# The middle state addition of a two-way token scan, and small products of the outer tokens, on GpSimd; new order on ScalarE and TensorE

## The edit

The added states of token pair 3 are no longer written by VectorE: ScalarE copies the second way's state into the free place of dec (keep_late), and GpSimd adds it to hs at the end of its slot (add_late). VectorE's chain has 15 operations in place of 16. The outer tokens' products of C and B (shares) go to GpSimd, for both halves of a tile at once, with only their sum on VectorE, and they are added by one matmul with a doubled identity in place of two. The orders of ScalarE's and TensorE's work in a slot are changed.

```diff
@@ -388,6 +393,9 @@
                 buf, s = (T.buf, (v - 1) // 2) if v else (1 - T.buf, 1)
                 par = (v + 1) % 2
+                pool.wait_ge(added, T.at(4, v + 1))
+                pool.wait_ge(chain, T.at(4 * OPS, OPS * v + OPS))
                 for r in range(4):
                     ns = slice(4 * r, 4 * r + 4)
                     part = hs[:, par, :, :].rearrange("p t (n d) -> p t n d", d=D)[:, :, ns, :]
@@ -402,25 +410,49 @@
                     tt(pair(g[:, h, :, :], p).rearrange("p t (n d) -> p t n d", d=D), u_rep, b_rep,
                        ALU.mult).then_inc(g_done, 1)
+            def add_late(T, v):
+                par = v % 2
+                pool.wait_ge(late, T.at(4, v + 1))
+                to = pair(hs[:, par, :, :], 3)
+                tt(to, to, pair(dec[:, par, :, :], 3), ALU.add).then_inc(added, 1)
+            def share(buf):
+                outer = bc_t[:, buf, :, 0:2, :]
+                tt(cb_mul[:], outer[:, :, :, 0:N], outer[:, :, :, N:2 * N], ALU.mult).then_inc(cb_mult, 1)
+            def shares(T):
+                pool.wait_ge(cb_sum, T.at(1, 1))
+                pool.wait_ge(y_done, T.at(4, 2))
+                for s in range(2):
+                    tt(cb_du[:, s, :, :, :], du_t[:, T.buf, s, :, 0:2, :],
+                       cb[:, s, :].unsqueeze(1).unsqueeze(3).to_broadcast([P, HALVES, 2, D]), ALU.mult).then_inc(cb_ok, 1)
             def slot(T, v):
-                pool.wait_ge(chain, T.at(4 * OPS, OPS * v + OPS))
-                if not (T.first and v == 0):
+                if T.first and v == 0:
+                    pool.wait_ge(chain, T.at(4 * OPS, OPS * v + OPS))
+                else:
                     times_c(T, v)
                 if not (T.last and v == 3):
                     if v == 3:
                         pool.wait_ge(misc_free, T.use("dut1") + 2)
+                        share(1 - T.buf)
                     inputs(*following(T, v))
+                if v == 0:
+                    shares(T)
+                add_late(T, v)
             def one_image(image):
                 T = lead_of(image)
                 pool.wait_ge(misc_free, T.use("dut1") + 2)
+                share(0)
                 inputs(0, 0, 0)
                 walk(pool, image, slot)
-                T = tail_of(image)
-                pool.wait_ge(chain, T.at(4 * OPS, OPS))
-                times_c(T, 0)
+                times_c(tail_of(image), 0)
+            pool.sem_inc(added, 1)
...
@@ -505,8 +537,7 @@
                 for n in range(4 * r, 4 * r + 4):
                     i = mm(yh, ident[:], hs[:, par, :, n * D:(n + 1) * D], start=n == 0, stop=n == N - 1)
                     if n == 0:
-                        for _ in range(2):
-                            mm(yh[:, 0:2 * D], ident[:], cb_du[:, s, h, :, :], start=False, stop=False)
+                        mm(yh[:, 0:2 * D], twice[:], cb_du[:, s, h, :, :], start=False, stop=False)
...
@@ -526,40 +557,48 @@
                 behind = not (T.first and v == 0)
                 if v == 3 and ahead:
                     pe.wait_ge(delta_ok, T.at(1, 2))
+                if ahead:
+                    exponents(T, v + 1, *following(T, v), 0)
+                    exponents(T, v + 1, *following(T, v), 1)
+                if v == 0 and not T.last:
+                    pe.wait_ge(x_in[nb], T.at(8, 16 if nb else 24))
+                    inner(T, nb, 0)
                 if behind:
                     before_sums(T, v)
-                for r in range(5):
-                    if ahead and r < 4:
-                        exponents(T, v + 1, *following(T, v), r)
-                    if behind and r > 0:
-                        sums(T, v, r - 1)
-                    if not T.last:
-                        if (v, r) == (0, 2):
-                            pe.wait_ge(x_in[nb], T.at(8, 16 if nb else 24))
-                            inner(T, nb, 0)
-                        if (v, r) == (0, 3):
-                            inner(T, nb, 1)
-                        if (v, r) == (0, 4):
-                            step_sizes(T, nb)
-                            step_sizes_out(T, 0)
-                    if (v, r) == (0, 4) and not T.first:
-                        turn_y(T, v, 1)
-                    if (v, r) == (1, 2) and not T.first:
-                        outputs(T)
-                    if not T.last:
-                        if (v, r) == (1, 3):
-                            step_sizes_out(T, 1)
-                        if (v, r) == (2, 2):
-                            b_and_c(T, nb)
-                        if (v, r) == (2, 4):
-                            pe.wait_ge(delta_ok, T.at(1, 2))
-                            turn_du(T, 0)
-                            turn_du(T, 1)
-                    if (v, r) == (2, 4):
-                        turn_y(T, v, 0)
-                    if (v, r) == (3, 4) and not T.last:
+                    sums(T, v, 0)
+                if v == 0 and not T.last:
+                    inner(T, nb, 1)
+                if v == 1 and not T.first:
+                    outputs(T)
+                if v == 2 and not T.last:
+                    b_and_c(T, nb)
+                if ahead:
+                    exponents(T, v + 1, *following(T, v), 2)
+                if behind:
+                    sums(T, v, 1)
+                if v == 0 and not T.last:
+                    step_sizes(T, nb)
+                if v == 1 and not T.last:
+                    step_sizes_out(T, 1)
+                if ahead:
+                    exponents(T, v + 1, *following(T, v), 3)
+                if behind:
+                    sums(T, v, 2)
+                    sums(T, v, 3)
+                if not T.last:
+                    if v == 0:
+                        step_sizes_out(T, 0)
+                    if v == 2:
+                        pe.wait_ge(delta_ok, T.at(1, 2))
+                        turn_du(T, 0)
+                        turn_du(T, 1)
+                    if v == 3:
                         gates(T, nb, 0)
                         gates(T, nb, 1)
+                if v == 0 and not T.first:
+                    turn_y(T, v, 1)
+                if v == 2:
+                    turn_y(T, v, 0)
...
@@ -858,13 +897,16 @@
                 if r == 0:
                     act.wait_ge(chain, T.at(4 * OPS, OPS * more))
+                if r == 2:
+                    act.wait_ge(added, T.at(4, more))
                 fn(pair(dec[:, more % 2, :, :], ROUNDS[r]), p_dec[:], ACT.Exp).then_inc(exp_done, 1)
...
                 act.wait_ge(g_done, T.at(16, 4 * more + 1))
-                act.wait_ge(chain, T.at(4 * OPS, OPS * more + 13))
+                act.wait_ge(chain, T.at(4 * OPS, OPS * more + 12))
...
+            def keep_late(T, v):
+                par = v % 2
+                act.wait_ge(chain, T.at(4 * OPS, OPS * v + OPS + 9))
+                fn(pair(dec[:, par, :, :], 3), p_du[:, 2 * par:2 * par + 2, :], ACT.Identity).then_inc(late, 1)
             def slot(T, v):
                 nb = 1 - T.buf
                 ahead = not (T.last and v == 3)
-                for r in range(3):
-                    if ahead:
-                        exponents(T, v + 1, r)
-                    keep(T, v, r + 1)
-                if not T.last:
-                    if v == 0:
-                        inner(T, nb, 0)
-                        inner(T, nb, 1)
-                    if v == 2:
-                        b_and_c(T, nb)
+                if ahead:
+                    exponents(T, v + 1, 0)
+                    exponents(T, v + 1, 1)
+                keep(T, v, 1)
+                if v == 0 and not T.last:
+                    inner(T, nb, 0)
                 if v == 1 and not T.first:
                     outputs(T)
+                keep(T, v, 2)
+                if v == 0 and not T.last:
+                    inner(T, nb, 1)
                 if v == 1 and not T.last:
                     soft_in(T, nb, 1)
+                if v == 2 and not T.last:
+                    b_and_c(T, nb)
+                keep(T, v, 3)
+                if v == 0 and not T.last:
+                    step_sizes(T)
+                if ahead:
+                    exponents(T, v + 1, 2)
+                if v != 2:
+                    keep_late(T, v)
                 if ahead:
                     exponents(T, v + 1, 3)
-                if v == 0 and not T.last:
-                    step_sizes(T)
                 if v == 2 or v == 0 and not T.first:
                     sums_out(T, v)
+                if v == 2:
+                    keep_late(T, v)
+                    if not T.last:
+                        turn_du(T, nb, 0)
+                if v == 0 and not T.last:
+                    soft_in(T, nb, 0)
+                if ahead:
+                    first_inputs(T, v + 1)
                 if not T.last:
-                    if v == 0:
-                        soft_in(T, nb, 0)
                     if v == 1:
                         softplus(T, 1)
```

(58 more changed lines are left out.)

## The computation

```python
def _forward(x, ...):                       # x: 4 images of 256 channels, 64 x 64 pixels
    xf = x as (pixels, TOK=8 tokens, 32)
    xp, z = split(xf @ W_in)
    xs = concat([xp, xp[:, ::-1]])          # both ways through the 8 tokens
    dts, Bs, Cs = split(xs @ W_x)           # 16 states
    delta = softplus(dts @ W_dt + b_dt + b_dt)
    def step(hst, (d_t, u_t, B_t, C_t)):
        hst = exp(d_t * A) * hst + (d_t * u_t) * B_t
        y_t = sum over the states of hst * C_t
    ys = scan(step) + xs * Ds
    y = (ys of one way + ys of the other, reversed) * gelu(z)
    y = group_norm(y @ W_out); x = x + y
# layer 1: two dynamic snake convolution blocks on the result, x + h
```

## Where the time went without the edit

| what | us |
|---|---|
| median time | 9513.96 |
| time of the profiled execution | 9514.73 |
| its span | 9512.9 |
| DVE busy, whole span | 7065.1 (74%) |
| PE busy, whole span | 7699.4 (81%) |
| POOL busy, whole span | 3852.1 (40%) |
| ACT busy, whole span | 3878.0 (41%) |
| 100 to 1500 us (layer 0): PE, DVE, ACT, POOL busy of 1400 | 1074.63, 1240.50, 698.06, 810.79 |
| 1700 to 2378 us (layer 1): PE, DVE busy of 678 | 630.14, 306.36 |

### Profiler output for the unedited kernel

One profiled execution on the slowest core, in us unless ns is written; L12 is line 12 of the kernel. 1 busy time (PEld: TensorE's weight loads), 2 busy tenths in 40 slices (PEclk: granted clock), 3 DMA queues, 4 the chain that ended last, 5 costly groups with the idle time before them and its releaser, 6 DMA issues. The chain is left out here.

```text
span 9512.9 us, 79836 instructions
## 1 busy us (share of the span) xinstructions
PE 7699.4 (81%) x23600; PEld 4112.1 (43%) x23600; DVE 7065.1 (74%) x7230; ACT 3878.0 (41%) x4771; POOL 3852.1 (40%) x2054
## 2 busy tenths in 40 slices
PE   6777777799777777779977777777997777777899
PEld 3444444344344444434434444443443444444344
DVE  6888889742798888974278888897427988988741
ACT  4455444112544544411255454441124554554112
POOL 4655556000465555600046555560004655665000
PEclk7787787899778778789977877788997887887999
DMA  0000000000000000000000000000000000000000
GB/s 9 4 2 2 2 4 0 32 8 16 7 4 2 2 2 4 0 32 8 16 7 4 2 2 3 3 0 32 8 16 7 4 2 2 3 2 0 32 8 18
DMA packets 30923, 75.39 MB, mean 8 GB/s; under 512 B 3024, under 2 KB 20312, under 8 KB 28632
## 3 DMA queue, kind: packets, MB, share of 16 engines
q1 hardware_dynamic: 30680, 72.72, 2.1%
HBM read 55.94 MB, written 16.78 MB: 8 GB/s over the span
## 5 line engine op out<-in xcount | busy, mean ns | idle before, releaser
L395 POOL TENSOR_TENSOR arena<-arena 128x1024 f32<-128x1024 f32 x1024 | 1930.9, 1917 | 2754.5 <-DVE arena L1232 2754.5
L402 POOL TENSOR_TENSOR arena<-arena 128x1024 f32<-128x1024 f32 x1024 | 1923.2, 1909 | 2203.7 <-ACT arena L840 2203.7
L506 PE MATMUL p_y<-arena,ident 128*128 128x256 f32 x8192 | 2387.8, 438 | 59.5 <-POOL arena L395 59.5
L496 PE MATMUL p_dec<-amat,arena 32*128 32x512 f32 x4096 | 1499.9, 816 | 1129.0 <-ACT arena L861 1129.0
L506 PEld LDWEIGHTS p_y<-arena,ident 128*128 128x128 f32 x8192 | 1693.4, 219 | 1093.2 <-issue 793.7
L861 ACT ACTIVATE arena<-p_dec 128x1024 f32<-128x1024 f32 x1024 | 1046.5, 1022 | 819.4 <-PE p_dec L496 639.5
L496 PEld LDWEIGHTS p_dec<-amat,arena 32*128 32x128 f32 x4096 | 384.2, 229 | 1769.2 <-ACT arena L861 1469.5
L1404 DVE TENSOR_TENSOR arena<-arena,img 128x512 f32<-128x512 f32 x64 | 44.1, 692 | 735.8 <-ACT arena L1026 735.8
L877 ACT ACTIVATE arena<-p_du 128x1024 f32<-128x1024 f32 x256 | 262.2, 1024 | 781.1 <-DVE p_du L1200 781.1
L1218 DVE TENSOR_TENSOR arena<-arena,p_du 128x1024 f32<-128x1024 f32 x256 | 312.5, 1221 | 306.3 <-ACT arena L883 303.7
L697 PE MATMUL p_dec<-arena 128*128 (+1 forms) x1152 | 500.9, 592 | 3.4 <-ACT arena L1000 2.6
(11 more groups left out here) (165 smaller groups left out, 12393.0 us busy)
## 6 DMA issues: line engine op xcount, KB each, us to landing
xt<-in_x SPq DMA_DIRECT2D x64, 256.0 KB, 2.7
arena<-in_x SPq DMA_DIRECT2D x4, 4096.0 KB, 19.8
out<-arena SPq DMA_DIRECT2D x32, 512.0 KB, 2.8
arena<-in_block SPq DMA_DIRECT2D x4, 3280.0 KB, 10.5
arena<-in_block SPq DMA_DIRECT2D x4, 1920.0 KB, 7.5
c_off<-in_off SPq DMA_DIRECT2D x1, 288.0 KB
w_in_x<-in_W_in_x SPq DMA_DIRECT2D x1, 128.0 KB
w_in_z<-in_W_in_z SPq DMA_DIRECT2D x1, 128.0 KB
```

The lines of the kernel that those rows point to most:

```text
L395: tt(part, part, c_rep, ALU.mult).then_inc(w_ready, 1)
L402: tt(pair(g[:, h, :, :], p).rearrange("p t (n d) -> p t n d", d=D), u_rep, b_rep, ALU.mult).then_inc(g_done, 1)
L496: i = mm(p_dec[:, n, :], delta[buf][ch, h, at:at + PX], amat[ch, h, :, :], start=True, stop=True)
L506: i = mm(yh, ident[:], hs[:, par, :, n * D:(n + 1) * D], start=n == 0, stop=n == N - 1)
```

## On the chip

The kernel now needs 1.6% more time.

The changed kernel takes 9667.75 us (median of 4 runs, 9662.76 to 9671.32), the kernel before 9513.93 us: a ratio of 1.0162, interval 1.0144 to 1.0179. It is slower by 154 us, where 230 us less were forecast.

The account below looks back on a forecast made before the run. VectorE, busy 1240.50 of 1400 us in layer 0, was taken as the bound. Per tile 16.8 us go and 13.2 come back, net 3.6; over 64 tiles 230 us less, so 9284 us, range 9060 to 9450.

Parts of the forecast that it names:

- 10.1 us of work per tile: VectorE, each tile: four additions, 4.9 us, and most of the small products, some 5.2 us, would go.
- GpSimd had room: Layer 0: GpSimd, busy 811 of 1400 us, was said to have room for the added work.
- The third slot's wait behind softplus: Third slot: softplus, ending some 3 us later, delays two Exps and the first copy; though the slot begins earlier, 5.5 us.
- The second slot's waits behind the evictions: Second slot: the third copy stands behind the step sizes' evictions on ScalarE, costing 5 us a tile.
- the charge for what the new order gives back: ScalarE's and TensorE's new order: 13.2 us a tile lost again, from the first copy, step sizes' evictions and softplus.
- the 6.7 us of old waits: VectorE's waits for the third copy and the next slot's first input, 8.9 and 4.4 us in two tiles, would go.
- 0.9 us for the first copy: First copy, now behind the second Exp on ScalarE: VectorE waits 0.9 us in each of three slots.
- The rival for a slower kernel: Softplus tail: five VectorE operations wait for GpSimd, 1.3 us each, 6.5 us a tile, 9700 us; chance of slower 0.12.

## Afterwards

### Why the prediction was wrong

**The main cause.** The kernel became 154 us slower because the change put ScalarE's copies of the running states, which VectorE's chain waits for, behind other work in the same in-order queue. (A tile of 256 pixels is worked in four slots, and a slot now has four such copies.) In the first slot of a tile this work is the gates' evictions with two table loads, the Exps, and evictions that wait for TensorE; in the second the outputs' and step sizes' evictions, which wait for TensorE; in the third all of softplus. VectorE's waits for copies rose from 304 to 1154 us. With ScalarE's instructions alone reordered so that the copies come ahead of most of these evictions, and the first ahead of the second Exp, the same kernel, additions on GpSimd and TensorE's order included, took 9044.6 us, 623 us less than the changed one and 4.9% less than before. With the new order alone, on the kernel before, it took 9906.2 us; with the move to GpSimd alone 9090.3 us. TensorE's granted clock does not explain the loss: as a share of full speed it was 0.80 in the mean from 100 to 1500 us before, 0.78 in the changed kernel, and in the fastest one 0.79, below the kernel before as well.

**What was right.** The prediction took 10.1 us of work per tile off VectorE; 9.8 were measured (7065.1 to 6437.8 us over 64 tiles). It said that GpSimd had room: GpSimd went from 3852.1 to 4509.0 us busy, and the move alone won 425 us. It saw that the first copy, the step sizes' evictions and softplus would give most of the gain back. The third slot's wait behind softplus, put at 5.5 us, was 5.4. The second slot's waits behind the evictions, put at 5 us, were 3.5 + 2.1 in the mean; here the sum came near in part by luck, since the larger of the two was the second copy's, behind the outputs' eviction, and the prediction had named neither that copy nor that eviction.

**The step that failed.** It is the charge for what the new order gives back, 13.2 us of idle time a tile. Less the 6.7 us of old waits that the forecast expected to go, that is 6.5 us more idle time; measured were 779/64 = 12.2 us. With the 9.8 us of work saved, that is 2.4 us lost a tile where 3.6 were to be won. Most of the gap is in the first slot, which the prediction charged with 0.9 us for the first copy and nothing more, and which became 6.4 us longer (22.5 to 28.9 us). In the means over tiles 2 to 15:
- The 0.9 us was read from the second slot, where no table load stands ahead of the Exps, and was used for the first slot too. There the gates' evictions and two table loads of 1.28 us put the first Exp 2.8 us behind the slot's start: the wait was 3.2 us. (In the second and fourth slots it was 1.2 and 1.0.)
- The new fourth copy was taken to be free. It stood behind an eviction that waits for TensorE and behind the third Exp, and cost 1.8 us.
- The third copy stood behind the second inner eviction: 0.8 us, in the sum nothing.
- The wait for the turned y, the sums that the gate at the slot's end needs, was taken as unchanged. It grew from 2.1 to 3.9 us (176.8 to 273.1 us over the whole span): TensorE makes it behind 16 matmuls of sums and the step sizes' output.

These are 6.6 us a tile above the charge; the three other slots are 0.9 us above theirs. With the first slot's order alone put back on ScalarE and TensorE, that slot took 25.3 us and the kernel 9454.8 us.

**The rival for a slower kernel.** The prediction's way to 9700 us came close in time and was wrong in its mechanism. It had VectorE's softplus tail, whose operands all lie in SBUF, wait for GpSimd. In the changed kernel those operations took 1218 to 1225 ns and the tensor-scalar one 686 ns in the mean, as before: the wait for the first copy, 5.4 us in that slot, held them back until GpSimd was done. The effect is there, though. With the first copy put back between the first two Exps, the tail came into GpSimd's work, and its first operation took 2154 ns in the mean of 64, so 1.5 us more a tile; the others kept their times, so it is 1.5 us and not five times 1.3. By the Trainium skill, page "SBUF — State Buffer", section "Terms", VectorE and GpSimd share a port pair that goes by an exclusive lock, so that the loser "fully blocks". The trace agrees: one such operation took 2.25 us in place of 0.69 and ended 0.5 us after GpSimd's last operation.

**Order and move don't add.** The order alone costs 391 us and the move alone wins 425; together they cost 154, so 188 us worse than the sum. In the kernel before, the small products ahead of the first and third slots and the longer chain covered part of the time in which ScalarE was still busy; with the move this cover is gone, and the same late copy is seen in full. In the third slot VectorE waits 2.0 us for the first copy with the new order alone and 5.4 with order and move; the small products take about 2.7 us. That is read from the traces and was not tried alone.

### What to carry to other kernels

When work is moved off the bounding engine and the queues of its helpers are reordered in the same step, cost the order by itself: for every instruction that the bounding engine waits for, ask what now stands ahead of it in its queue and what that waits for, in each kind of slot, since one slot's timeline does not stand for one that follows a table load. Put the copies that the bounding engine waits for ahead of evictions that wait for a third engine. Here the order of one engine's queue decided between 1.6% slower and 4.9% faster.

### What was not expected of the hardware

An addition of 128x1024 on GpSimd takes 2356 ns, its multiplications of the same size, in which one or both operands are repeated by a zero step, 1911 ns. The groups of the changed kernel (count | busy us, mean ns | idle before):

```profile
L403 POOL TENSOR_TENSOR arena<-arena 128x1024 f32<-128x1024 f32 x1024 | 1924.5, 1911 | 676.8 <-DVE arena L1286 667.3
...
L418 POOL TENSOR_TENSOR arena<-arena 128x1024 f32<-128x1024 f32 x256 | 603.1, 2356 | 985.5 <-ACT arena L931 985.5
```

Whether the operation or the repeated operand makes the difference is open. VectorE's operation of that size takes 1.22 us.
